# Score pieces of the first two head groups over 128 rows, with the keys' rows of ones loaded ahead of the first store

**Profile.** The page is one execution under the profiler, slowest core; times in us unless marked ns, Lnnn a source line. Parts: engine busy times, 40 slices in busy tenths (PEclk is TensorE's granted clock), DMA queues, the critical chain, the costliest instruction groups (busy, mean ns, idle before and its releaser), DMA issues.

```text
span 815.5 us, 12196 instructions
## 1 busy us (share of the span) xinstructions
PE 714.7 (88%) x4454; PEld 352.4 (43%) x4454; DVE 602.0 (74%) x1377; ACT 435.7 (53%) x827; POOL 153.3 (19%) x203
## 2 busy tenths in 40 slices
PE   5689889999999999999999998698899999823990
PEld 3533222333333333333333333356667777622780
DVE  6788999989888998899977662659786676750343
ACT  3502656676767657677677775242456555302530
POOL 7601000001030120001100012201120003353451
PEclk9856999999999999999999999898899999855996
DMA  5678500000700005100000000500000000003006
GB/s 132 172 136 134 137 1 1 2 1 3 114 2 1 1 1 91 27 2 2 1 1 1 1 1 14 220 1 0 1 1 1 1 2 27 14 17 72 25 27 167
DMA packets 30895, 31.66 MB, mean 39 GB/s; under 512 B 3988, under 2 KB 27164, under 8 KB 30564
## 3 DMA queue, kind: packets, MB, share of 16 engines
q1 hardware_dynamic: 28372, 27.76, 15.5%
q0 software_dynamic: 1792, 2.54, 1.0%
q10 hardware_dynamic: 672, 0.59, 0.2%
HBM read 20.64 MB, written 11.12 MB: 39 GB/s over the span
## 4 chain that ended last, share of the span: by engine, by line
PE 70%; DVE 19%; issue 3%; ACT 2%; DMA 2%; POOL 1%; SPq 1%; POOLq 0%; ACTq 0%; DVEq 0%
PE ps L1250 67%; DVE tmax L919 8%; DVE KS L1073 1%; SPq L383 1%; DVE stats L816 1%; DVE nrm L830 1%; POOL slot_in_dram L605 1%; DVE QS L937 1%; PE ps L1341 1%; ACT pT L687 1%; DMA KS<-picked_dram 1%; DVE mv L821 1%; PE ps L1614 1%; PE ps L1333 0%; PE ps L1458 0%
## 5 line engine op out<-in xcount | busy, mean ns | idle before, releaser
L687 ACT ACTIVATE pT<-ps 128x512 f32<-128x512 f32 (+3 forms) x640 | 298.2, 537 | 170.8 <-PE ps L1250 169.0
L919 DVE TENSOR_REDUCE tmax<-ps 128x1 f32<-128x512 f32 (+3 forms) x640 | 349.0, 603 | 53.9 <-PE ps L1250 51.4
L1250 PE MATMUL ps<-KS,QS 96*128 96x512 bf16 (+3 forms) x640 | 227.0, 368 | 13.5 <-DVE tmax L919 9.3
L1250 PE MATMUL ps<-QS,KS 104*128 104x512 bf16 (+3 forms) x640 | 220.9, 352 | 3.4 <-ACT pT L687 1.6
L1250 PE MATMUL ps<-pT,Vg 128*32 128x512 f32 (+3 forms) x1280 | 150.7, 543 | 0.3 <-ACT pT L687 0.2
L1250 PEld LDWEIGHTS ps<-KS,QS 96*128 96x128 bf16 x640 | 63.2, 99 | 163.9 <-DVE tmax L919 132.3
L583 POOL TENSOR_SCALAR_AFFINE_SELECT pT<-pT 128x512 f32<-128x512 f32 x64 | 40.7, 636 | 405.3 <-ACT pT L687 405.3
L1250 PEld LDWEIGHTS ps<-QS,KS 104*128 104x128 bf16 x640 | 62.3, 98 | 71.4 <-ACT pT L687 31.7
L758 ACT ACTIVATE KS<-ps 128x1024 f32<-128x1024 f32 x32 | 32.8, 1024 | 51.3 <-PE ps L1250 51.3
L1250 PE MATMUL ps<-hT,pfold 128*128 128x512 f32 x128 | 60.1, 592 | 0.0
L1250 PE MATMUL ps<-causal,identb 128*128 128x128 bf16 x256 | 59.5, 233 | 0.0
(11 more groups left out here) (200 smaller groups left out, 672.9 us busy)
## 6 DMA issues: line engine op xcount, KB each, us to landing
QS<-in_L_ffn_w_dram SPq DMA_DIRECT2D x2, 2048.0 KB, 10.2
KS<-qk_parts_dram SPq DMA_DIRECT2D x9, 384.0 KB
qk_parts_dram<-shared SPq DMA_DIRECT2D x24, 128.0 KB, 2.5
picked_dram<-zeros SPq DMA_DIRECT2D x1, 2048.0 KB, 18.6
KS<-picked_dram SPq DMA_DIRECT2D x8, 256.0 KB, 5.0
QS<-qk_parts_dram SPq DMA_DIRECT2D x6, 256.0 KB
slot_in_dram<-zeros SPq DMA_DIRECT2D x1, 1320.0 KB, 13.2
QS<-qk_parts_dram SPq DMA_DIRECT2D x3, 384.0 KB
```

The source lines that it names most:

```text
L687: act.activation(pT[:, u % 3, j, off:CW], ps[:, n % 3, off:CW], ACT.Exp, scale=SCALE)\
L919: dve.tensor_reduce(tmax[:, it % 2, HG * qi + j, kc:kc + 1], ps[:, 3 + a % 3, 0:w], AX.X, ALU.max).then_inc(a_maxed, 1)
L1250: return pe.matmul(o, lhsT, rhs, start=start, stop=stop, skip_group_check=True)
```

**Old kernel.**

| | before |
|---|---|
| median of 3 runs | 817.99 us |
| profiled execution | 817.23 us, span 815.5 us |
| TensorE busy | 714.7 us (88%), mean granted clock 0.928 |
| VectorE busy | 602.0 us (74%) |
| ScalarE busy | 435.7 us (53%) |
| chain that ended last | PE 70%, DVE 19% |

**Computes.**

```python
h = _layernorm(x) * (1 + ca) + sa
Q, K, V = (heads(h @ W) for W in (WQ, WK, WV))        # 16 heads of width 8
score = einsum('bhqd,bhkd->bhqk', Q, K) / sqrt(8)
score = score + mask                                   # causal
score = exp(score - max(score, axis=-1, keepdims=True))
out = einsum('bhqk,bhkd->bhqd', score / sum(score, axis=-1, keepdims=True), V)
x = x + ga * (out @ WO)
```

**Change tried.** Pieces of groups 0 and 1 contract over all 128 rows of `QS` and `KS`, those of groups 2 and 3 over 96 as before. The added rows of `QS` (96 to 127) are still zero when such a piece is computed, as both buffers were cleared and an item's maxima are written after its pieces; so the product stays the same. Since the pieces now read the rows of ones in `KS`, those of buffer 0 are loaded ahead of the first store of parts (behind a wait for the row of ones that GpSimd sets), and TensorE waits for them ahead of the first piece in place of the first score unit.

```diff
@@ SyncE
+            sp.wait_ge(heads_free[0], 1)
+            load_ones(0)
             store_parts(0)
             store_parts(1)
-            sp.wait_ge(heads_free[0], 1)
             sp.wait_ge(qk_stored[0], 16 * 6)
             load_heads(0, 0, 0, CW, first_loaded[0])
             store_parts(2)
-            load_ones(0)
             store_parts(3)
@@ TensorE, score_piece
-                ins = mm(o, QS[0:ROWS, g % 2, j, P * (CT * c + qi):P * (CT * c + qi) + P],
-                         KS[0:ROWS, g % 2, j, CW * kc:CW * kc + w], True, kc < c)
+
+                rows = P if g < 2 else ROWS
+                ins = mm(o, QS[0:rows, g % 2, j, P * (CT * c + qi):P * (CT * c + qi) + P],
+                         KS[0:rows, g % 2, j, CW * kc:CW * kc + w], True, kc < c)
@@ TensorE, ahead of the first piece
             pe.wait_ge(pat_ready, 1)
+            pe.wait_ge(heads_loaded[0], heads_there(0))
             pe.wait_ge(first_loaded[0], 16 * LOADS)
             for a in range(piece_end[0]):
                 score_piece(a)
             turn_maxima(0)
-            pe.wait_ge(heads_loaded[0], heads_there(0))
```

**Effect.** The edit hardly moved the run time (-0.28%).

| | before | after |
|---|---|---|
| median of 15 runs | 817.85 us (817.00 to 819.15) | 815.56 us (814.38 to 817.19) |
| profiled execution, span | 817.23 us, 815.5 us | 815.41 us, 813.7 us |
| mean granted clock | 0.928 | 0.941 |

The ratio is 0.9972 with a 95% interval of 0.9964 to 0.9980: faster by 0.28%, or 2.3 us.

A forecast was written before the change was run, and what follows sets the result against it. The prediction took VectorE, nearly full from 50 to 77 us, as the bound, so only its idle time could return. Terms of 0.3, 0.2 and 1.0 us made 1.5 us off 818.0 us; it wrote 816.4 us, range 814.9 to 818.4.

The forecast's parts named there:

- The clock goes by rows too: From 50 us on, the clock follows rows in use as well as busy time; 128-row pieces lift it; 7 in 10.
- Only VectorE's idle time comes back: In 50 to 77 us, a full clock returns only VectorE's idle time: 1.48 us in 50-55, 1.73 us in 75-80.
- 0.3 us at the start: From 50 to 55 us, 0.3 us of VectorE's 1.48 us idle time, mostly start-up, comes back.
- 0.2 us in between: Between the stretches 50 to 55 and 75 to 80 us, another 0.2 us comes back.
- 1.0 us at the wait behind the f32 product with V: From 75 to 80 us, about 1.0 of VectorE's 1.73 us idle comes back, as awaited matmuls run twice as fast.
- The order of loads: SyncE's queue: first stores from 20.1 us, not 19.50; a 2.3 us wait absorbs 0.6 us; later 2.55 us earlier.
- The strongest rival: After 80 us, faster TensorE idles more, clock falls again: about 2.5 us net cost, 820.5 us; slower given 0.08.

**Why the prediction was right about the clock and too low in its sum.**

**The main cause.** The kernel is faster because matmuls over 128 rows in place of 96 bring TensorE's clock back to 2.4 GHz some 22 us sooner at the start of the attention: the granted clock rises from 0.50 to 1.00 at 55.2 us, before at 77.4 us. The matmuls in question are the pieces (128 queries by up to 512 keys) whose maxima VectorE takes; VectorE waits less for them. With the added rows alone (from the second item on), and the old order of loads, the kernel took 815.58 us (ratio 0.9970, 0.9958 to 0.9982); with the new order alone it took 817.97 us (ratio 1.0000, 0.9991 to 1.0009). The change as a whole measured 815.56 us against 817.85. All executions bear the trace out: their mean clock is 0.937 to 0.945 with pieces over 128 rows, and 0.922 to 0.929 with all pieces over 96.

**The clock goes by rows too.** The prediction inferred this from two stretches of the trace before, at 7 in 10: the clock came back during the short pieces of the first item, where mask matmuls over 128 rows alternate with the pieces, but not during the longer 96-row pieces that followed. It said that TensorE was busier in the second stretch. That was misread: it compared with 45 to 50 us, most of which lies behind the rise of the clock. Ahead of the rise TensorE was just as busy, for all of every microsecond from 41 to 46 us (windows of 1 us of the kernel before; TensorE's busy time follows the comma, the granted clock is the third number from the end):

```profile
45.00:46.00 1.00, 1.00 (x5) 0.46 (x4) 1.00 (x4) 0.00 (x0) 0.00 (x0) 0.50 0.59 164
46.00:47.00 1.00, 0.88 (x4) 0.20 (x2) 1.00 (x3) 0.00 (x0) 0.00 (x0) 0.65 0.00 0
```

The inference held all the same. In the trace before TensorE was busy for all of the 5 us from 60 to 65 us and stayed at 0.50; with 128 rows it was at 1.00 from 55.2 us on. With 104 rows the kernel took 817.20 us, in place of 815.56, and the clock of its trace rose at 66 us; rows 104 to 127 hold zeros in both operands, so rows of nothing but zeros count for the clock. The added rows don't change the result, as those of the queries are zeros. In the traces with 96 rows the clock came back soon after the product with V, whose eight f32 matmuls contract over 128 rows: at 77.4 us before (product from 75.20 to 77.13 us), at 78.3 us with the new order alone (75.53 to 77.47 us). That fits, but this product differs in its type too, so it is no proof. The Trainium skill, in "TensorE: Matmul & The Clock Gate", section "What's actually happening", has the clock set by how busy TensorE has been, between 1.2 and 2.4 GHz. The two levels agree with the 0.50 and 1.00 of these traces. That busy time alone decides, if it is read as the busy time of a trace, does not agree with 22 us at 0.50 in which TensorE was busy for 4.5 to 5.0 of every 5 us, and there the measurement decides.

**A matmul over more rows isn't faster or slower in itself.** From 120 to 200 us both kernels run at the full clock, and the groups of pieces there, before and then after, read (busy us, mean ns of one):

```profile
L1250 PE MATMUL ps<-KS,QS 96*128 96x512 bf16 x94 | 35.2, 383 | 1.5 <-DVE tmax L919 1.2
L1250 PEld LDWEIGHTS ps<-KS,QS 96*128 96x128 bf16 x118 | 11.4, 97 | 35.6 <-DVE tmax L919 30.1
```

```profile
L1250 PE MATMUL ps<-KS,QS 128*128 128x512 bf16 x87 | 32.7, 383 | 1.6 <-DVE tmax L919 1.3
L1250 PEld LDWEIGHTS ps<-KS,QS 128*128 128x128 bf16 x118 | 11.4, 97 | 35.0 <-DVE tmax L919 29.6
```

A piece takes 383 ns and its weight load 97 ns in both. The same page of the Trainium skill says, under "Step-by-step: what each phase is for", that the time of a weight load goes by columns and not by rows; the two pairs of lines agree. With 128 rows in the first group's pieces alone, the kernel took 815.52 us, the same as with both groups.

**Only VectorE's idle time comes back.** The prediction bounded the gain by VectorE's idle time, not by TensorE's time at half clock, and that was the right bound: 22 us at half clock gave back about 2 us, as VectorE, which takes the maxima, was busy for 4.97 us of 5 in the middle of them (60 to 65 us).

**The terms of the sum.** The prediction added up 1.5 us (which gives 816.5 us, where it wrote 816.4): 0.3 us at the start, 0.2 us in between, 1.0 us at the wait behind the f32 product with V. From the first to the third copy of maxima (each closes the maxima of one item) the gain is 1.89 us (56.16 to 54.27 us), and 2.07 us against the kernel with the new order alone, which began the stretch at the same time.

Up to the second copy the gain is 0.55 us, close to the 0.5 us of the first two terms, but by luck. The 0.3 us at the start did not come: VectorE's two waits there, 1.15 and 0.35 us, became 1.13 and 0.35 us, as the clock rose only at 55.2 us. The other 0.53 us came between there and the second copy, where 0.2 us had been put.

Behind the second copy the gain is 1.34 us. The wait at the product with V fell from 1.71 to 0.42 us, by 1.29 us, where the prediction took 1.0. Two things add up there: the time from the start of the product to the next maximum fell from 2.30 us (75.20 to 77.50) to 1.32 (74.70 to 76.02), by 0.98 us, as forecast; and a faster TensorE reached the product earlier against VectorE: it began 0.90 us before VectorE ran dry (at 75.60 us), where before it was 0.59 us (75.79 us). The prediction halved the time of the work and left out the lead. The two traced executions are 1.8 us apart, the medians 2.3 us; the difference is not placed, and the interval of the ratio (1.6 to 2.9 us) holds both.

**The order of loads cost nothing that could be measured.** The prediction had the first stores of SyncE's queue begin at 20.1 us in place of 19.50 and the delay of 0.6 us absorbed by a later wait of 2.3 us. They began at 20.15 us, and the queue still waited 2.2 us for VectorE. The kernel with the new order alone, at 817.97 us, against 817.88 before, shows that neither this delay nor the lead of the queue later counts. That lead was to be 2.55 us; a load of heads that began at 46.35 us now begins at 44.46, 1.9 us sooner.

**The strongest rival, a relapse of the clock, is real but missed the path.** It was to cost 2.5 us net after 80 us, because a faster TensorE idles more between pieces. In the changed kernel's trace the clock holds. With the rows alone it fell once more, from 69.7 to 73 us, and cost next to nothing, since VectorE was full. Why it fell stays open: TensorE was busy for 3.39 us of 65 to 70 us there, and for 3.27 us in the changed kernel, where the clock held. With 104 rows it rose at 66 us and fell from 76.4 to 83 us, and from 75.02 us TensorE carried the chain for 7.21 us; that kernel took 817.20 us.

**What to carry to other kernels.**

Where TensorE sits at 1.2 GHz although it is busy all the time, look at how many rows its matmuls use: padding the contraction with rows that one operand holds at zero cost no time in the matmul here (383 ns over 96 rows and over 128) and can bring the full clock back. Before counting on it, read which engine is full in that stretch; only the idle time of the engine that TensorE keeps waiting comes back (here 2 of 22 us), and in pricing such a wait count the lead that the faster engine builds up, not only its shorter work. Pad only where the clock is low: the same rows at the full clock changed nothing.

**What was unexpected of the hardware.**

Pieces over 104 rows, which also reach into the last quarter of the 128 rows, did not do what pieces over 128 did: in the trace the clock rose at about 66 us in place of 55 and relapsed 10 us later, and the mean clock of the 12 runs (0.928 to 0.938) lies between those of 96 rows (0.922 to 0.929) and of 128 (0.937 to 0.945), with some overlap. The rows that make the difference between 104 and 128 hold zeros in both operands.
